# One chunk of a chunked scan: scaling moved to ScalarE, its transpose, copy and product cut by tile, and new order tables

## The chip, the cores and the metric

The kernel runs on the 8 cores of one Trainium2 chip. Each core computes two of the 16 batch elements, with no exchange between cores. The time is the device time in microseconds of the slowest core. A profiled execution is shown for the slowest core only.

## The reference, cut to what matters

A graph layer comes first (four masks from `adj`, masked sums of the normalised `x`, products with four weights, bias, residual). Then a feed-forward part is scanned 30 times over the same activations, and this is where the time goes:

```
def step(h, _):
    h = h + 0.01 * jnp.tanh(h)
    h = h * jax.nn.sigmoid(h)
    h = _layernorm(h, ln_w, ln_b)
    h = jnp.einsum('bsc,dc->bsd', h, W) + b
    return (h, None)
x, _ = jax.lax.scan(step, x, None, length=N_ITERS)      # N_ITERS = 30
```

Rows are independent of each other in this scan; the features are 128.

## The kernel before, in words

A core holds 2 x 512 rows of 128 features. They are cut into four chunks 0 to 3 of 256 rows: two tiles of 128 rows by 128 features each. Chunks 0 and 1 are the first batch element, chunks 2 and 3 the second, whose graph part ends some 10 us later. A chunk's step of the scan, with h in PSUM, is:

- tanh (ScalarE, ACT, L415) from h; u = h + 0.01 tanh (VectorE, DVE, L547)
- turn (TensorE, PE, L369): two transposes of u to PSUM; silu_T (ACT, L425): silu of the transposed u, to vT; product (PE, L378): two fp32 products of vT with the centred and scaled weight w2, into h
- beside that, silu (ACT, L420) of u to v; stats (DVE, L445) of both tiles; var (DVE L566 or GpSimd, POOL, L287); rstd (POOL, L291): a power of -0.5 on 128x2 numbers
- scale (DVE, L560): h times the per-row rstd, in place in PSUM; bias (PE, L387): adds the bias to h. Then the next step's tanh may start.

Each engine runs its instructions strictly in the order of its list in `ORDER`. An entry ("scale", 2, 2) stands for the stage, the chunk, and how many steps it is behind the loop's counter n: in pass n it handles step n - 2. `run_scan` goes over the list once for each n. Semaphores, one for each stage and chunk, make every stage wait for its inputs. So the four lists together set which instruction waits behind which. `VAR_ON_DVE` follows from the list: chunks 0 and 1 had their var on DVE, chunks 2 and 3 on POOL.

The eight PSUM banks hold h of the four chunks (banks 0, 1, 4, 5) and the transposed u (banks 2, 3, 6, 7).

Of the kernel before, what the change touches and what calls it, by code (L numbers as in the profile page):

```python
# [6 lines left out]
ACT = mybir.ActivationFunctionType  # L7
# [15 lines left out]

ORDER = {
    "act": (
        ("silu_T", 0, 1), ("silu", 3, 2), ("tanh", 1, 1), ("silu_T", 3, 2), ("tanh", 2, 1), ("silu", 1, 1),
        ("silu_T", 1, 1), ("silu", 2, 1), ("tanh", 0, 0), ("silu_T", 2, 1), ("tanh", 3, 1), ("silu", 0, 0),
    ),
    "dve": (
        ("stats", 0, 1), ("var", 0, 1), ("scale", 2, 2), ("stats", 3, 2), ("u", 1, 1), ("scale", 0, 1),  # L30
        ("u", 2, 1), ("stats", 1, 1), ("var", 1, 1), ("scale", 3, 2), ("stats", 2, 1), ("u", 0, 0),
        ("scale", 1, 1), ("u", 3, 1),
    ),
    "pe": (
        ("turn", 3, 2), ("product", 0, 1), ("bias", 2, 2), ("product", 3, 2), ("turn", 1, 1), ("turn", 2, 1),
        ("bias", 0, 1), ("product", 1, 1), ("bias", 3, 2), ("turn", 0, 0), ("product", 2, 1), ("bias", 1, 1),
    ),
    "pool": (
        ("var", 3, 2), ("rstd", 3, 2), ("rstd", 1, 1), ("var", 2, 1), ("rstd", 2, 1), ("rstd", 0, 0),
    ),  # L40
}

VAR_ON_DVE = tuple(c for stage, c, _ in ORDER["dve"] if stage == "var")
MOST_STEPS_BEHIND = max(behind for order in ORDER.values() for _, _, behind in order)
# [4 lines left out]
def build(nc, x, adj_t, gnn_weight, gnn_bias, ln_columns, ffn_w, ffn_b, units, out):  # L49
# [4 lines left out]
    P, B, T, D = x.shape  # L54
# [5 lines left out]
    TPC = 2  # L60
    CPB = T // TPC
    C = B * CPB
# [5 lines left out]
    with ExitStack() as ctx:  # L68
# [6 lines left out]
        def sems(name, n):  # L75
            return [sem(f"{name}_{i}") for i in range(n)]
# [47 lines left out]
        def bank(i, tiles):  # L124
            return psum[:, i, 0:tiles * D].rearrange("p (j d) -> p j d", d=D)

        h_ps = [bank(4 * (c // CPB) + c % CPB, TPC) for c in range(C)]
        uT_ps = [bank(4 * (c // CPB) + CPB + c % CPB, TPC) for c in range(C)]
        hT_ps = [psum[:, 4 + r, :] for r in range(R)]
        y_ps = [bank(2 + c, TPC) for c in range(C)]  # L130
        warm_ps = bank(7, T)
# [42 lines left out]
        s_rstd = sems("s_rstd", C)  # L174
        s_uT = sems("s_uT", C)
        s_vT = sems("s_vT", C)
        s_product = sems("s_product", C)
        s_scaled = sems("s_scaled", C)
        s_sum = sems("s_sum", C)
# [10 lines left out]
        def run_scan(engine, stages, first=()):  # L190


            for n in range(N_ITERS + 1 + MOST_STEPS_BEHIND):
                for name, c, behind in ORDER[engine]:
                    step = n - behind
                    if 0 <= step < N_ITERS + (name == "u") and not (step == 0 and c < CPB and name in first):
                        stages[name](c, step)
# [106 lines left out]
        @block.tensor  # L304
        def _(pe):
            def prepare_w2():

                pe.wait_ge(s_prep_dve, 1)
                nc.tensor.matmul(w2_ps, centre[:, :], wT_scaled[:, :], start=True, stop=True)
                nc.tensor.matmul(wlnb_ps, ln_col[:, 1:2], wT[:, :], start=True, stop=True).then_inc(s_prep_pe, 1)  # L310

            def sum_masks(b, half, r):

                if half == 0 and b >= 1:

                    pe.wait_ge(s_hT, (b - 1) * R + r + 1)
                pe.wait_ge(s_masks, (b * HALVES + half) * R + r + 1)
                for part_of_x, written in ((x_hi, s_hi), (x_lo, s_lo)):
                    pe.wait_ge(written, b * HALVES + half + 1)
                    for i in range(half * HT, (half + 1) * HT):  # L320
                        last = nc.tensor.matmul(hT_ps[r], part_of_x[:, b, i, :], masks[:, b, r, i, :],  # L321
                                                start=(i == 0 and part_of_x is x_hi),
                                                stop=(i == T - 1 and part_of_x is x_lo))
                if half == HALVES - 1:
                    last.then_inc(s_h_sum, 1)

            def times_weights(c, r):


                b = c // CPB  # L330
                pe.wait_ge(s_hT, b * R + r + 1)
                for t in range(TPC):
                    j = c % CPB * TPC + t
                    last = nc.tensor.matmul(y_ps[c][:, t, :], hT[:, b, r, j * P:(j + 1) * P], wg[:, r, :],  # L334
                                            start=(r == 0 and t == 0), stop=(r == R - 1 and t == TPC - 1))
                if r == R - 1:
                    last.then_inc(s_y, 1)


            pe.wait_ge(s_ones, 3)  # L340
            for _ in range(WARM_UP):
                nc.tensor.matmul(warm_ps, ones3[:, :], ones3[:, :].unsqueeze(1).broadcast_to([P, T, P]),
                                 start=True, stop=True)
            for r in range(R):
                sum_masks(0, 0, r)
            for r in range(R - 1):
                sum_masks(0, 1, r)
            prepare_w2()
            pe.wait_ge(s_wg, 16)
            for c in range(CPB):  # L350
                times_weights(c, 0)
            sum_masks(0, 1, R - 1)
            for c in range(CPB):
                for r in range(1, R):
                    times_weights(c, r)
            for half in range(HALVES):
                for r in range(R):
                    sum_masks(1, half, r)

            pe.wait_ge(s_hT, R + CPB)  # L360
            for c in range(CPB, C):
                for r in range(R):
                    times_weights(c, r)

            def step_turn(c, step):

                pe.wait_ge(s_u[c], step + 1)
                for t in range(TPC):
                    last = nc.tensor.transpose(uT_ps[c][:, t, :], u[:, c, t, :], ident[:, :])  # L369
                last.then_inc(s_uT[c], 1)  # L370

            def step_product(c, step):

                pe.wait_ge(s_vT[c], step + 1)
                if step == 0:
                    pe.wait_ge(s_prep_dve, 2)
                for t in range(TPC):
                    last = nc.tensor.matmul(h_ps[c][:, t, :], vT[:, c, t, :], w2[:, :],  # L378
                                            start=(t == 0), stop=(t == TPC - 1))
                last.then_inc(s_product[c], 1)  # L380

            def step_bias(c, step):

                pe.wait_ge(s_scaled[c], step + 1)
                if step == 0:
                    pe.wait_ge(s_bias3, 48)
                nc.tensor.matmul(h_ps[c], ones3[:, :], bias3[:, :].unsqueeze(1).broadcast_to([P, TPC, D]),  # L387
                                 start=False, stop=True, skip_group_check=True).then_inc(s_h[c], 1)

            run_scan("pe", {"turn": step_turn, "product": step_product, "bias": step_bias})  # L390

        @block.scalar
        def _(act):

            act.wait_ge(s_warm, 1)
            nc.scalar.activation(warm[:, :], warm[:, :], ACT.Silu).then_inc(s_warm, 1)

            def copy_h(b, r):

                act.wait_ge(s_h_sum, b * R + r + 1)  # L400
                nc.scalar.activation(hT[:, b, r, :], hT_ps[r], ACT.Identity,  # L401
                                     scale=1.0 / SPLIT_SCALE).then_inc(s_hT, 1)

            for r in range(R):
                copy_h(0, r)

            def step_tanh(c, step):

                if step == 0:
                    act.wait_ge(s_h0, c + 1)  # L410
                    src = h0[:, c]
                else:
                    act.wait_ge(s_h[c], step)
                    src = h_ps[c]
                nc.scalar.activation(tanh_out[:, c], src, ACT.Tanh).then_inc(s_tanh[c], 1)  # L415

            def step_silu(c, step):

                act.wait_ge(s_u[c], step + 1)
                nc.scalar.activation(v[:, c], u[:, c], ACT.Silu).then_inc(s_v[c], 1)  # L420

            def step_silu_T(c, step):

                act.wait_ge(s_uT[c], step + 1)
                nc.scalar.activation(vT[:, c], uT_ps[c], ACT.Silu).then_inc(s_vT[c], 1)  # L425

            for c in range(CPB):
                step_tanh(c, 0)
            for c in range(CPB):
                step_silu(c, 0)  # L430
            for r in range(R):
                copy_h(1, r)
            run_scan("act", {"tanh": step_tanh, "silu_T": step_silu_T, "silu": step_silu}, first=("tanh", "silu"))

        @block.vector
        def _(dve):
# [169 lines left out]
```

## Time and profile before

| | |
|---|---|
| median of 3 runs | 177.75 us (177.35 to 179.06) |
| the profiled execution | 178.08 us |
| its span, slowest core (core 5) | 176.2 us (cores 172.5 to 176.2) |
| busy share of DVE, PE, ACT, POOL | 88%, 83%, 72%, 63% |
| PE weight loads, busy share | 63% |
| mean granted TensorE clock of core 5 | 0.961 |

The span is from the first to the last instruction; 1.9 us of the time lie around it. The graph part fills about the first 37 us of it, the scan the rest. Each row of a timeline is one instruction with its start, its duration, engine, line, shapes and, in brackets, how long its engine had been idle before it and what ended that. Durations of neighbours on an engine overlap, so the distance of two starts is often less than a duration.

### The profile page before, as it was taken

Reading aid. Unit: us, or ns where it says so; the run is one execution under the profiler, and the core shown is the slowest. Engines: PE = TensorE matmul, PEld = TensorE weight load, DVE = VectorE, ACT = ScalarE, POOL = GpSimd, SP = SyncE. Lnnn points to the kernel's source line nnn. Section 1 sums busy time; section 2 is a strip of 40 time slices with the busy share of each in tenths; the row PEclk is TensorE's granted clock in tenths of the full one; section 3 lists DMA queues with packets and bytes.
Section 4 is the critical chain, followed back from the end, with each engine's and each line's share of the span. In section 5 each row is a group of like instructions: output and inputs, shape, how many; then the busy total and the mean of one; then the engine's idle time right before and its main releaser. Section 6 shows DMA issues by size and latency. Waiting matters only on the chain.

```text
span 176.2 us, 3226 instructions; the slowest of 8 cores (172.5 to 176.2 us)
## 1 busy us (share of the span) xinstructions
PE 147.0 (83%) x982; PEld 111.2 (63%) x982; DVE 154.6 (88%) x492; ACT 126.9 (72%) x370; POOL 111.6 (63%) x204
## 2 busy tenths in 40 slices
PE   6259999948888888888888888888888888888881
PEld 2013674938777777777777777777777777776650
DVE  3089996277999999999999999999999999999992
ACT  3000415246899999999999899999999999998960
POOL 4404595125777777777777677777777777776761
PEclk9957999996999999999999999999999999999996
DMA  5990000000000000000000000000000000000012
GB/s 66 146 219 31 0 2 0 4 0 0 4 4 0 0 0 6 0 0 0 0 4 2 2 0 4 0 0 0 0 6 0 0 4 4 0 0 2 0 33 89
DMA packets 2564, 2.77 MB, mean 16 GB/s; under 512 B 497, under 2 KB 1906, under 8 KB 2546
## 3 DMA queue, kind: packets, MB, share of 16 engines
q0 software_dynamic: 576, 1.05, 4.7%
q1 hardware_dynamic: 1970, 1.51, 2.8%
q8 instruction: 8, 0.13, 0.3%
q14 instruction: 10, 0.08, 0.2%
HBM read 3.08 MB, written 0.52 MB: 20 GB/s over the span
## 4 chain that ended last, share of the span: by engine, by line
DVE 69%; PE 16%; issue 6%; DMA 5%; POOL 1%; ACT 0%; POOLq 0%; DVEq 0%
DVE psum L560 28%; DVE stats L445 22%; DVE u L547 16%; PE psum L321 9%; DMA adjT<-adj_t 5%; PE psum L334 4%; DVE var L566 1%; PE psum L378 1%; PE psum L369 1%; POOL rstd L291 1%; PE psum L387 1%; ACT tanh_out L415 0%; POOLq L68 0%; POOL rstd L251 0%; DVE xn L463 0%
## 5 line engine op out<-in xcount | busy, mean ns | idle before, releaser
L291 POOL TENSOR_TENSOR rstd<-var,minus_half 128x2 f32<-128x2 f32 x120 | 83.7, 698 | 38.2 <-DVE var L566 33.2
L378 PE MATMUL psum<-w,vT 128*128 128x128 f32 x480 | 77.6, 285 | 0.5 <-ACT vT L425 0.5
L378 PEld LDWEIGHTS psum<-w,vT 128*128 128x128 f32 x480 | 63.8, 193 | 4.9 <-ACT vT L425 0.9
L369 PE MATMUL psum<-ident,u 128*128 128x128 f32 x240 | 49.8, 289 | 17.6 <-DVE u L547 17.6
L560 DVE TENSOR_TENSOR psum<-psum,rstd 128x256 f32<-128x256 f32 x120 | 51.6, 430 | 2.1 <-PE psum L378 0.8
L425 ACT ACTIVATE vT<-psum 128x256 f32<-128x256 f32 x120 | 45.9, 383 | 9.4 <-PE psum L369 3.5
L445 DVE BATCH_NORM_STATS2 stats<-v 128x6 f32<-128x256 f32 x120 | 51.0, 425 | 0.5 <-ACT v L420 0.5
L420 ACT ACTIVATE v<-u 128x256 f32<-128x256 f32 x120 | 49.5, 413 | 1.7 <-DVE u L547 1.6
L415 ACT ACTIVATE tanh_out<-psum 128x256 f32<-128x256 f32 x116 | 44.3, 382 | 7.7 <-PE psum L387 6.6
L547 DVE SCALAR_TENSOR_TENSOR u<-tanh_out,psum 128x256 f32<-128x256 f32 x116 | 47.3, 408 | 0.3 <-ACT tanh_out L415 0.2
L369 PEld LDWEIGHTS psum<-ident,u 128*128 128x128 f32 x240 | 27.2, 142 | 31.0 <-DVE u L547 30.6
L387 PE MATMUL psum<-bias,ones 128*128 128x256 bf16 x120 | 33.7, 281 | 1.7 <-DVE psum L560 1.7
L401 ACT ACTIVATE hT<-psum 128x512 f32<-128x512 f32 x8 | 4.6, 594 | 18.5 <-PE psum L321 18.5
L387 PEld LDWEIGHTS psum<-bias,ones 128*128 128x128 bf16 x120 | 11.8, 98 | 7.0 <-DVE psum L560 2.7
L287 POOL TENSOR_SCALAR var<-stats 128x2 f32<-128x2 f32 x60 | 13.1, 218 | 4.1 <-DVE stats L445 4.1
L321 PE MATMUL psum<-masks,x_hi 128*128 128x512 f16 x32 | 10.9, 425 | 5.2 <-DVE x_hi L468 5.2
L566 DVE TENSOR_SCALAR var<-stats 128x2 f32<-128x2 f32 x60 | 10.2, 170 | 2.1
L321 PE MATMUL psum<-masks,x_lo 128*128 128x512 f16 x32 | 10.7, 420 | 0.0
L480 DVE TENSOR_SCALAR masks<-adjT 128x1024 f16<-128x1024 bf16 x16 | 5.7, 414 | 5.2 <-DMA adjT<-adj_t 5.2
L321 PEld LDWEIGHTS psum<-masks,x_hi 128*128 128x128 f16 x32 | 3.3, 106 | 9.9 <-DVE masks L480 6.3
L245 POOL TENSOR_TENSOR rstd<-var,minus_half 128x2 f32<-128x2 f32 x4 | 2.8, 704 | 10.7 <-DVE var L450 10.7
L334 PEld LDWEIGHTS psum<-wg,hT 128*128 128x128 f32 x64 | 7.6, 192 | 0.5 <-issue 0.2
(41 smaller groups left out, 54.8 us busy)
## 6 DMA issues: line engine op xcount, KB each, us to landing
adjT<-adj_t POOLq DMA_DIRECT2D x4, 256.0 KB, 8.7
x<-x SPq DMA_DIRECT2D x4, 128.0 KB, 5.5
out<-x SPq DMA_DIRECT2D x4, 128.0 KB, 1.9
wg<-gnn_weight SPq DMA_DIRECT2D x1, 256.0 KB, 8.6
ident<-units SPq DMA_DIRECT2D x1, 64.0 KB, 8.0
wT<-ffn_w SPq DMA_DIRECT2D x1, 64.0 KB
gnn_bias_rows<-gnn_bias SPq DMA_DIRECT2D x1, 64.0 KB, 8.8
bias<-part SPq DMA_DIRECT2D x3, 0.2 KB, 1.7
```

Of the source, the lines that this page charges most:

```text
L291: nc.gpsimd.tensor_tensor(rstd[:, c], var[:, c], minus_half[:, 0:TPC], ALU.pow)\
L321: last = nc.tensor.matmul(hT_ps[r], part_of_x[:, b, i, :], masks[:, b, r, i, :], start=(i == 0 and part_of_x is x_hi), stop=(i == T - 1 an ...
L334: last = nc.tensor.matmul(y_ps[c][:, t, :], hT[:, b, r, j * P:(j + 1) * P], wg[:, r, :], start=(r == 0 and t == 0), stop=(r == R - 1 and t ...
L369: last = nc.tensor.transpose(uT_ps[c][:, t, :], u[:, c, t, :], ident[:, :])
L378: last = nc.tensor.matmul(h_ps[c][:, t, :], vT[:, c, t, :], w2[:, :], start=(t == 0), stop=(t == TPC - 1))
L387: nc.tensor.matmul(h_ps[c], ones3[:, :], bias3[:, :].unsqueeze(1).broadcast_to([P, TPC, D]), start=False, stop=True, skip_group_check=True ...
L415: nc.scalar.activation(tanh_out[:, c], src, ACT.Tanh).then_inc(s_tanh[c], 1)
L420: nc.scalar.activation(v[:, c], u[:, c], ACT.Silu).then_inc(s_v[c], 1)
L425: nc.scalar.activation(vT[:, c], uT_ps[c], ACT.Silu).then_inc(s_vT[c], 1)
L445: return nc.vector.bn_stats(st.rearrange("p t s -> p (t s)"), src.rearrange("p t d -> p d t"))
L547: nc.vector.scalar_tensor_tensor(out=u[:, c], in0=tanh_out[:, c], scalar=TANH_SHARE, in1=h0[:, c] if step == 0 else h_ps[c], op0=ALU.mult, ...
L560: nc.vector.tensor_tensor(h_ps[c], h_ps[c], over_features(rstd[:, c]), ALU.mult)\
```

## The change: chunk 2 goes another way, and all lists are new

- Chunk 2's scaling is done by ACT: one activation (Identity) for each of its two tiles, with the tile's rstd as a per-row pointer scale, in place in PSUM. It waits for both products and for rstd. DVE has three scalings a step, not four.
- Chunk 2's turn, copy and product go by tile: PE transposes v (so after silu, not u), one tile at a time (turn_1, turn_0), into two banks; ACT copies each tile of 128x128 to vT (copy_1, copy_0) in place of silu_T; PE multiplies tile 1 first, then tile 0 (product_1, product_0).
- The transposed u of chunk 3 moves from bank 7 to the upper half of bank 5, as banks 6 and 7 hold chunk 2's tiles.
- All four lists are new. By them var of chunks 3 and 0 is on DVE, that of chunks 1 and 2 on POOL. No var stands right behind its own stats on DVE.

```diff
     "act": (
-        ("silu_T", 0, 1), ("silu", 3, 2), ("tanh", 1, 1), ("silu_T", 3, 2), ("tanh", 2, 1), ("silu", 1, 1),
-        ("silu_T", 1, 1), ("silu", 2, 1), ("tanh", 0, 0), ("silu_T", 2, 1), ("tanh", 3, 1), ("silu", 0, 0),
+        ("copy_0", 2, 2), ("silu_T", 3, 2), ("tanh", 1, 1), ("silu", 0, 1), ("scale", 2, 2), ("silu", 1, 1),
+        ("silu_T", 0, 1), ("tanh", 2, 1), ("tanh", 3, 1), ("silu_T", 1, 1), ("silu", 2, 1), ("silu", 3, 1),
+        ("copy_1", 2, 1), ("tanh", 0, 0),
     ),
     "dve": (
-        ("stats", 0, 1), ("var", 0, 1), ("scale", 2, 2), ("stats", 3, 2), ("u", 1, 1), ("scale", 0, 1),
-        ("u", 2, 1), ("stats", 1, 1), ("var", 1, 1), ("scale", 3, 2), ("stats", 2, 1), ("u", 0, 0),
-        ("scale", 1, 1), ("u", 3, 1),
+        ("u", 2, 1), ("u", 3, 1), ("scale", 0, 1), ("stats", 2, 1), ("scale", 1, 1), ("stats", 3, 1),
+        ("u", 0, 0), ("var", 3, 1), ("u", 1, 0), ("stats", 0, 0), ("scale", 3, 1), ("var", 0, 0),
+        ("stats", 1, 0),
     ),
     "pe": (
-        ("turn", 3, 2), ("product", 0, 1), ("bias", 2, 2), ("product", 3, 2), ("turn", 1, 1), ("turn", 2, 1),
-        ("bias", 0, 1), ("product", 1, 1), ("bias", 3, 2), ("turn", 0, 0), ("product", 2, 1), ("bias", 1, 1),
+        ("product", 3, 2), ("turn", 0, 1), ("bias", 2, 2), ("bias", 3, 2), ("turn", 1, 1), ("product", 0, 1),
+        ("product", 1, 1), ("turn_1", 2, 1), ("bias", 0, 1), ("turn_0", 2, 1), ("turn", 3, 1), ("bias", 1, 1),
+        ("product_1", 2, 1), ("product_0", 2, 1),
     ),
     "pool": (
-        ("var", 3, 2), ("rstd", 3, 2), ("rstd", 1, 1), ("var", 2, 1), ("rstd", 2, 1), ("rstd", 0, 0),
+        ("rstd", 3, 2), ("rstd", 0, 1), ("var", 1, 1), ("rstd", 1, 1), ("var", 2, 1), ("rstd", 2, 1),
     ),
...
-        uT_ps = [bank(4 * (c // CPB) + CPB + c % CPB, TPC) for c in range(C)]
+        uT_ps = [bank(4 * (c // CPB) + CPB + c % CPB, TPC) for c in range(C - 1)]
+        uT_ps.append(psum[:, 5, TPC * D:2 * TPC * D].rearrange("p (j d) -> p j d", d=D))
+        vT_tile_ps = [psum[:, 6, 0:D], psum[:, 7, 0:D]]
...
+            def turn_tile(t):
+                def step_turn_tile(c, step):
+
+                    pe.wait_ge(s_v[c], step + 1)
+                    nc.tensor.transpose(vT_tile_ps[t], v[:, c, t, :], ident[:, :]).then_inc(s_vT_ps[t], 1)
+                return step_turn_tile
+
+            def product_tile(t, first, last):
+                def step_product_tile(c, step):
+
+                    pe.wait_ge(s_vT_tile[t], step + 1)
+                    if step == 0:
+                        pe.wait_ge(s_prep_dve, 2)
+                    nc.tensor.matmul(h_ps[c][:, t, :], vT[:, c, t, :], w2[:, :], start=first, stop=last)\
+                        .then_inc(s_product_tile[t], 1)
+                return step_product_tile
...
+            def copy_tile(t):
+                def step_copy_tile(c, step):
+
+                    act.wait_ge(s_vT_ps[t], step + 1)
+                    nc.scalar.activation(vT[:, c, t], vT_tile_ps[t], ACT.Identity).then_inc(s_vT_tile[t], 1)
+                return step_copy_tile
+
+            def step_scale(c, step):
+
+                for t in range(TPC):
+                    act.wait_ge(s_product_tile[t], step + 1)
+                act.wait_ge(s_rstd[c], step + 1)
+                for t in range(TPC):
+                    last = nc.scalar.activation(h_ps[c][:, t], h_ps[c][:, t], ACT.Identity, scale=rstd[:, c, t:t + 1])
+                last.then_inc(s_scaled[c], 1)
```

## Rows read from the trace of the kernel before

**Rows 1.** The page, part 4: shares of the chain that ended last, by engine.

```profile
DVE 69%; PE 16%; issue 6%; DMA 5%; POOL 1%; ACT 0%; POOLq 0%; DVEq 0%
```

**Rows 2.** Timeline of DVE, 99.87 to 104.28: start us, us, engine, line, operation.

```profile
99.87 0.17 DVE L566 TENSOR_SCALAR var<-stats 128x2 f32<-128x2 f32 x1
99.95 0.43 DVE L560 TENSOR_TENSOR psum<-psum,rstd 128x256 f32<-128x256 f32 x1
100.29 0.42 DVE L445 BATCH_NORM_STATS2 stats<-v 128x6 f32<-128x256 f32 x1
100.63 0.40 DVE L547 SCALAR_TENSOR_TENSOR u<-tanh_out,psum 128x256 f32<-128x256 f32 x1
100.95 0.42 DVE L560 TENSOR_TENSOR psum<-psum,rstd 128x256 f32<-128x256 f32 x1
...
101.61 0.43 DVE L445 BATCH_NORM_STATS2 stats<-v 128x6 f32<-128x256 f32 x1
102.08 0.17 DVE L566 TENSOR_SCALAR var<-stats 128x2 f32<-128x2 f32 x1
...
104.28 0.17 DVE L566 TENSOR_SCALAR var<-stats 128x2 f32<-128x2 f32 x1
```

**Rows 3.** Timeline of POOL in the same stretch.

```profile
100.12 0.69 POOL L291 TENSOR_TENSOR rstd<-var,minus_half 128x2 f32<-128x2 f32 x1 [0.51 <-DVE var L566]
100.80 0.22 POOL L287 TENSOR_SCALAR var<-stats 128x2 f32<-128x2 f32 x1
101.10 0.71 POOL L291 TENSOR_TENSOR rstd<-var,minus_half 128x2 f32<-128x2 f32 x1
```

**Rows 4.** Timeline of all engines, the scan's last rstd, scaling and sum.

```profile
171.71 0.71 POOL L291 TENSOR_TENSOR rstd<-var,minus_half 128x2 f32<-128x2 f32 x1
172.52 0.43 DVE L560 TENSOR_TENSOR psum<-psum,rstd 128x256 f32<-128x256 f32 x1 [0.55 <-POOL rstd L291]
...
173.44 0.43 DVE L543 TENSOR_TENSOR x<-psum,x 128x256 f32<-128x256 f32 x1 [0.49 <-PE psum L387]
```

**Rows 5.** Timeline of all engines, 104.02 to 104.85.

```profile
104.02 0.27 PE L387 MATMUL psum<-bias,ones 128*128 128x256 bf16 x1
...
104.05 0.41 ACT L420 ACTIVATE v<-u 128x256 f32<-128x256 f32 x1
104.13 0.38 PE L369 MATMUL psum<-ident,u 128*128 128x128 f32 x2
...
104.34 0.61 PE L378 MATMUL psum<-w,vT 128*128 128x128 f32 x4
104.36 0.38 ACT L415 ACTIVATE tanh_out<-psum 128x256 f32<-128x256 f32 x1
104.36 0.43 DVE L560 TENSOR_TENSOR psum<-psum,rstd 128x256 f32<-128x256 f32 x1
...
104.62 0.39 ACT L425 ACTIVATE vT<-psum 128x256 f32<-128x256 f32 x1
...
104.85 0.28 PE L387 MATMUL psum<-bias,ones 128*128 128x256 bf16 x1
```

**Rows 6.** Timeline of all engines: two places where the second really waited.

```profile
43.19 0.38 ACT L415 ACTIVATE tanh_out<-psum 128x256 f32<-128x256 f32 x1 [0.67 <-PE psum L387]
...
43.61 0.42 DVE L547 SCALAR_TENSOR_TENSOR u<-tanh_out,psum 128x256 f32<-128x256 f32 x1 [0.18 <-ACT tanh_out L415]
...
170.87 0.38 ACT L425 ACTIVATE vT<-psum 128x256 f32<-128x256 f32 x1
...
171.30 0.71 PE L378 MATMUL psum<-w,vT 128*128 128x128 f32 x4
```

**Rows 7.** The page, part 5: ACT's copies of 512 columns (busy us, mean ns, idle before).

```profile
L401 ACT ACTIVATE hT<-psum 128x512 f32<-128x512 f32 x8 | 4.6, 594 | 18.5 <-PE psum L321 18.5
```

**Rows 8.** Timeline of DVE at the scan's start: h and first scaling of chunk 3.

```profile
37.13 0.60 DVE L498 TENSOR_SCALAR h<-x,st,rstd 128x128 f32<-128x128 f32 x2 [0.32 <-POOL rstd L251]
...
44.49 0.43 DVE L560 TENSOR_TENSOR psum<-psum,rstd 128x256 f32<-128x256 f32 x1
```

More of the change, by code:

```diff
@@ L25 @@
     "act": (
-        ("silu_T", 0, 1), ("silu", 3, 2), ("tanh", 1, 1), ("silu_T", 3, 2), ("tanh", 2, 1), ("silu", 1, 1),
-        ("silu_T", 1, 1), ("silu", 2, 1), ("tanh", 0, 0), ("silu_T", 2, 1), ("tanh", 3, 1), ("silu", 0, 0),
+        ("copy_0", 2, 2), ("silu_T", 3, 2), ("tanh", 1, 1), ("silu", 0, 1), ("scale", 2, 2), ("silu", 1, 1),
+        ("silu_T", 0, 1), ("tanh", 2, 1), ("tanh", 3, 1), ("silu_T", 1, 1), ("silu", 2, 1), ("silu", 3, 1),
+        ("copy_1", 2, 1), ("tanh", 0, 0),
     ),
     "dve": (
-        ("stats", 0, 1), ("var", 0, 1), ("scale", 2, 2), ("stats", 3, 2), ("u", 1, 1), ("scale", 0, 1),
-        ("u", 2, 1), ("stats", 1, 1), ("var", 1, 1), ("scale", 3, 2), ("stats", 2, 1), ("u", 0, 0),
-        ("scale", 1, 1), ("u", 3, 1),
+        ("u", 2, 1), ("u", 3, 1), ("scale", 0, 1), ("stats", 2, 1), ("scale", 1, 1), ("stats", 3, 1),
+        ("u", 0, 0), ("var", 3, 1), ("u", 1, 0), ("stats", 0, 0), ("scale", 3, 1), ("var", 0, 0),
+        ("stats", 1, 0),
     ),
     "pe": (
-        ("turn", 3, 2), ("product", 0, 1), ("bias", 2, 2), ("product", 3, 2), ("turn", 1, 1), ("turn", 2, 1),
-        ("bias", 0, 1), ("product", 1, 1), ("bias", 3, 2), ("turn", 0, 0), ("product", 2, 1), ("bias", 1, 1),
+        ("product", 3, 2), ("turn", 0, 1), ("bias", 2, 2), ("bias", 3, 2), ("turn", 1, 1), ("product", 0, 1),
+        ("product", 1, 1), ("turn_1", 2, 1), ("bias", 0, 1), ("turn_0", 2, 1), ("turn", 3, 1), ("bias", 1, 1),
+        ("product_1", 2, 1), ("product_0", 2, 1),
     ),
     "pool": (
-        ("var", 3, 2), ("rstd", 3, 2), ("rstd", 1, 1), ("var", 2, 1), ("rstd", 2, 1), ("rstd", 0, 0),
+        ("rstd", 3, 2), ("rstd", 0, 1), ("var", 1, 1), ("rstd", 1, 1), ("var", 2, 1), ("rstd", 2, 1),
     ),
 }
+BY_TILE = 2
+PRODUCT_FIRST = 1
 VAR_ON_DVE = tuple(c for stage, c, _ in ORDER["dve"] if stage == "var")
@@ L176, in build @@
         s_vT = sems("s_vT", C)
+        s_vT_ps = sems("s_vT_ps", TPC)
+        s_vT_tile = sems("s_vT_tile", TPC)
+        s_product_tile = sems("s_product_tile", TPC)
         s_product = sems("s_product", C)
@@ L388, in step_bias @@
                                  start=False, stop=True, skip_group_check=True).then_inc(s_h[c], 1)
-            run_scan("pe", {"turn": step_turn, "product": step_product, "bias": step_bias})
+            run_scan("pe", {"turn": step_turn, "product": step_product, "turn_0": turn_tile(0),
+                            "turn_1": turn_tile(1), "product_0": product_tile(0, PRODUCT_FIRST == 0, PRODUCT_FIRST == 1),
+                            "product_1": product_tile(1, PRODUCT_FIRST == 1, PRODUCT_FIRST == 0), "bias": step_bias})
         @block.scalar
@@ L432, in _ @@
                 copy_h(1, r)
-            run_scan("act", {"tanh": step_tanh, "silu_T": step_silu_T, "silu": step_silu}, first=("tanh", "silu"))
+            run_scan("act", {"tanh": step_tanh, "silu_T": step_silu_T, "silu": step_silu,
+                             "copy_0": copy_tile(0), "copy_1": copy_tile(1), "scale": step_scale}, first=("tanh", "silu"))
         @block.vector
```

## The prediction

> **What bounds the kernel now.** I read the chain of waits first: it is on VectorE (DVE) for 69% of the span [rows 1]. Then DVE's timeline inside the scan, for the reason [rows 2]. Its records last 0.40 to 0.43 us, but the next one starts 0.32 to 0.34 us later: starts are the currency. Scaling to statistics is 0.34, statistics to u 0.34, u to scaling 0.32, statistics to their own var 0.47, var to the next 0.08. From one var of chunk 0 (99.87) to the next (104.28) is one step of all four chunks: 4.41 us without a gap. So DVE sets the pace, and ScalarE (ACT), TensorE (PE) and GpSimd (POOL) follow with small gaps. Third, I read what one engine's start costs the next one where it really waited, since that is what decides once DVE has room:
> - A var on DVE to its rstd on POOL is 0.25 us; that rstd to the next var on POOL 0.68; that var to its own rstd 0.30 [rows 3].
> - rstd to the scaling that waits for it: 171.71 to 172.52, 0.81 us, which is the 0.71 of the rstd and 0.10 behind its end [rows 4]. An rstd that starts after a wait lasts 0.69 [rows 3], which makes 0.79.
> - Scaling to bias 0.49, bias to a turn behind it 0.11, turn to silu_T 0.49, product to the next on PE 0.51, silu to tanh 0.31, tanh to silu_T 0.26 [rows 5].
> - tanh to u 0.42, silu_T to product 0.43 [rows 6].
>
> **The change, part by part.**
>
> *DVE.* One of four scalings leaves (0.34), and neither var stands right behind its own statistics (2 x 0.13, from 0.47 against 0.34): 4.41 - 0.34 - 0.26 = 3.81 us of work in a step. Were DVE still the bound, 29 steps would give 17 us. That takes every other wait as hidden, so they must be looked at.
>
> *ACT.* It gains two copies and two scalings of 128 columns. A 512-column activation is 0.594 us [rows 7], a 256-column one 0.38 [rows 5], so 128 columns are worth 0.11 and a 128-column one takes 0.27 - 0.11 = 0.16 of issue. Sum: 4 tanh at 0.28, 4 silu at 0.31, 3 silu_T at 0.28, 4 small ones at 0.16 = 3.84 us. No row before has an activation with a per-row pointer. From below nothing excludes a hair less than 0.16, as it writes PSUM; from above, two that overlap nothing take 0.38 each as a full one does, 0.76 against my 0.32. I take 0.32, as the nearest rows (plain activations that read PSUM) overlap their successor. Behind the new wait (products of both tiles, rstd of chunk 2) stand silu of chunk 1, silu_T of chunk 0 and tanh of chunk 2.
>
> The Trainium skill (ScalarE: Activation LUTs, "What ACT_TABLE_LOAD costs") says that each [128,1] pointer operand adds about 93 ns to an activation with constants. Its plain price for 512 columns, 0.61 us, agrees with the 0.594 here; the pointer itself no row shows. By the page the two scalings would take 0.51 and not 0.32; the dearest ring through them, below, would come to 4.41, and the sum would stay.
>
> *PE.* Same passes: chunk 2's turn and product are cut in two, nothing is added. A turn takes 0.21 and a product 0.51 behind their neighbours, a bias 0.11 [rows 5]: 4 x 0.83 = 3.3 us, under the others. I cost the cut at nothing; PE's gaps of 1 us per step cover it.
>
> *The new order.* Each engine takes its list strictly in turn, so the lists close rings: chains of starts that end at the same instruction one step later. The step can't be shorter than any ring. I added up those that alternate between engines. **Ring A, DVE and POOL**: scaling 3 -> var 0 on DVE (0.34) -> rstd 0 (0.25) -> var 1 on POOL (0.68) -> rstd 1 (0.30) -> scaling 1 (0.81) -> statistics 3 (0.34) -> u 0 (0.34) -> var 3 (0.32) -> rstd 3 (0.25) -> scaling 3 (0.79) = **4.42 us**. Every link is a position in the new DVE and POOL tables, and the "behind" numbers add to one step. Two waits for an rstd lie in it, with DVE idle in both; before there was one short POOL stretch between each var and its scaling, just covered by four DVE instructions [rows 2, 3]. **Ring B, ACT and PE**: tanh 0 -> copy_0 (0.26) -> silu_T 3 (0.16) -> tanh 1 (0.27) -> u 1 (0.42) -> statistics 0 (0.33) -> scaling 3 (0.34) -> bias 3 (0.49) -> turn 1 (0.11) -> silu_T 1 (0.49) -> product 1 (0.43) -> turn_1 of chunk 2 (0.51) -> copy_1 (0.35, half the turn's passes) -> tanh 0 (0.16) = **4.32 us**. **Ring C**, through ACT's scaling: tanh 0 to silu_T 1 on ACT alone (2.77 by the prices above), product 1 (0.43), turn_1 (0.51), copy_1 (0.35), tanh 0 (0.16) = 4.22. Ring A is the longest: 4.42 for 4.41. The 0.6 us taken off DVE come back as its waits for POOL.
>
> *The ends.* Before, chunk 3's scaling ran a full list late: its first is at 44.49 [rows 8], its last at 172.52 [rows 4], 128.0 us for 29 steps. In the new lists chunks 2 and 3 come first. Their start: h of chunk 3 is written from 37.13 for 0.60 [rows 8]; tanh 3 37.8; u 3 38.2; silu_T 1, in the list behind tanh 3, 38.1; product 1 38.5, done 39.3 (39.6 at PE's lower clock); scaling 1, statistics 3, bias 0, tanh 0, u 0 40.5; var 3 and rstd 3 41.2; then scaling 3 near 42.0, with 0.2 for slow PE passes 42.2. That is 2.3 us sooner. What follows the last scaling (bias, sum, store) stays as before, 176.2 - 172.52 = 3.7 us. Loads, graph part and stores are untouched; SP and POOL's loads are not moved past anything.
>
> *Sum.* 42.2 + 29 x 4.42 (128.2) + 0.4 (pauses that before's shorter last step hid) + 3.7 = 174.5 us of span; with the 1.9 us around it 176.4, against 178.08 of the profiled run, which lies 0.33 above the median of 177.75. So **176.1 us**. A link's error of 0.01 to 0.02 over ten links puts the step at 4.36 to 4.48, 174.3 to 178 us. About 1%, 1.8 us, is what a measurement of this kernel can tell from no change.
>
> **Rivals.**
> - *R1, the POOL waits are cheaper.* Speaks for it: rstd to scaling was blocked only in the scan's end, where the engines are idle; in the steady part the 0.83 between them [rows 2, 3] may be DVE's own queue. With 0.75 twice ring A is 4.32, no more than ring B: 29 x 0.10 = 2.9 less, 173.2; if B's links are short as well, 172.4.
> - *R2, slower: ScalarE's per-row scaling holds the queue.* Place: the two scalings ahead of silu 1. Ring C is 4.22, so it decides from 0.20 us more than my 0.32 for the pair. If neither overlaps its neighbour (0.27 + 0.05 each, 0.64), C is 4.54: 29 x 0.12 = 3.5 more, 179.6. At the upper bound 0.76 it is 4.66, 183. Against it: activations here overlap [rows 5].
> - *R3, the early start isn't worth anything.* PE's clock, or chunk 1 waiting behind tanh 3, eats the 2.3 us: 178.4.
> - *R4, DVE's relief arrives whole.* POOL's work is off the path and the step falls to ACT's sum, 3.84: 29 x 0.57 = 16.5 less, 160. For it: DVE is gapless now. Against it: ring A needs only the tables.
>
> **How the numbers follow.** Ring A as summed 0.50 (of it 0.20 faster, 0.27 the same, 0.03 slower, since 176.1 lies at the bound), R1 0.20 and R4 0.05 faster, R3 0.10 the same, R2 0.15 (0.13 slower, 0.02 same). Faster 0.45, same 0.39, slower 0.16. The range takes in R1 and R2 without its upper bound: 172.4 to 180.2.
>
> **What would show it.** In the timeline of DVE: 13 instructions a step, a start of 4.42 us later for the same one, gaps ahead of scaling 1 and scaling 3, both ended by POOL's rstd, some 0.6 us together. In the waits: DVE scaling on rstd 15 us or more in the scan, where it was 0.8. In the chain: POOL from 1% to a third. First scaling of chunk 3 near 42. Wrong if these gaps end at PE or ACT (B or C), if the small scalings start more than 0.26 apart (R2), or if DVE has none (R4).

## The result and the profile after

The changed kernel takes 176.28 us (median of 20 runs, 175.51 to 176.92) against 177.9 us of the kernel before beside it (20 runs). The ratio is 0.9905, 95% interval 0.9887 to 0.9923: about 1% faster. Its profiled execution has a span of 173.9 us where it was 176.2. The forecast was 176.1.

The chain of waits of the changed kernel, by engine and by line (the page, part 4). It answers to [rows 1]:

```profile
ACT 51%; PE 31%; issue 6%; DVE 5%; DMA 5%; POOL 1%; POOLq 0%; DVEq 0%
```

VectorE has left the chain (69% to 5%). The timeline of VectorE, one step from var of chunk 0 to the next var of chunk 0, answers to [rows 2]:

```profile
104.51 0.16 DVE L612 TENSOR_SCALAR var<-stats 128x2 f32<-128x2 f32 x1
...
106.52 0.43 DVE L606 TENSOR_TENSOR psum<-psum,rstd 128x256 f32<-128x256 f32 x1
106.86 0.42 DVE L491 BATCH_NORM_STATS2 stats<-v 128x6 f32<-128x256 f32 x1
107.20 0.41 DVE L593 SCALAR_TENSOR_TENSOR u<-tanh_out,psum 128x256 f32<-128x256 f32 x1
107.52 0.17 DVE L612 TENSOR_SCALAR var<-stats 128x2 f32<-128x2 f32 x1
107.85 0.42 DVE L593 SCALAR_TENSOR_TENSOR u<-tanh_out,psum 128x256 f32<-128x256 f32 x1 [0.17 <-ACT tanh_out L444]
108.19 0.42 DVE L491 BATCH_NORM_STATS2 stats<-v 128x6 f32<-128x256 f32 x1
108.56 0.43 DVE L606 TENSOR_TENSOR psum<-psum,rstd 128x256 f32<-128x256 f32 x1
108.90 0.16 DVE L612 TENSOR_SCALAR var<-stats 128x2 f32<-128x2 f32 x1
```

GpSimd in the same step, answering to [rows 3]:

```profile
104.75 0.69 POOL L301 TENSOR_TENSOR rstd<-var,minus_half 128x2 f32<-128x2 f32 x1 [1.03 <-DVE var L612]
105.41 0.22 POOL L297 TENSOR_SCALAR var<-stats 128x2 f32<-128x2 f32 x1
105.71 0.71 POOL L301 TENSOR_TENSOR rstd<-var,minus_half 128x2 f32<-128x2 f32 x1
...
107.76 0.69 POOL L301 TENSOR_TENSOR rstd<-var,minus_half 128x2 f32<-128x2 f32 x1 [0.18 <-DVE var L612]
```

A step is 108.90 - 104.51 = 4.39 us, where it was 4.41: VectorE lost 0.6 us of work a step and 0.02 us came of it. Ring A of the prediction can be followed through both listings, link by link: var 0 104.51, rstd 0 104.75, var 1 105.41, rstd 1 105.71, scaling 1 106.52 (0.81, as summed), statistics 3 106.86, u 0 107.20, var 3 107.52, rstd 3 107.76, scaling 3 108.56 (0.80), var 0 108.90. No link has slack beyond a hundredth or two, and the sum is 4.39 for the 4.42 forecast.

But the profile's own chain of waits follows another ring, over the same step. Its pieces in order of time (start us, us, what; L455 is a copy, L470 silu_T, L449 silu, L464 the two scalings, L405 a product, L386 turn_1):

```profile
106.55 0.28 ACT vT L455
106.82 0.27 ACT tanh_out L444
107.10 0.17 ACT vT L455
107.27 0.28 ACT vT L470
107.54 0.14 ACT tanh_out L444
107.68 0.43 ACT v L449
108.12 0.49 ACT psum L464 x2
108.61 0.33 ACT v L449
108.94 0.28 ACT vT L470
109.21 0.55 ACT tanh_out L444 x2
109.76 0.28 ACT vT L470
...
110.09 0.71 PE psum L405 x4
110.80 0.12 PE psum L386
...
110.94 0.28 ACT vT L455
```

This is ring C: copy_1, tanh 0, copy_0, silu_T 3, tanh 1, silu 0, the two scalings, silu 1, silu_T 0, tanh 2, tanh 3, silu_T 1, product 1, turn_1, and copy_1 again, 110.94 - 106.55 = 4.39 us. The prediction had 4.22 for it. Two rings have the same length, and a chain that follows the last release at each step names only one of them.

**Where the 2.3 us of span came from.** First and last scaling of chunk 3 in the changed kernel, answering to [rows 8] and [rows 4]:

```profile
36.89 0.60 DVE L544 TENSOR_SCALAR h<-x,st,rstd 128x128 f32<-128x128 f32 x2 [0.32 <-POOL rstd L261]
...
41.69 0.43 DVE L606 TENSOR_TENSOR psum<-psum,rstd 128x256 f32<-128x256 f32 x1 [0.50 <-PE psum L405]
...
170.46 0.43 DVE L606 TENSOR_TENSOR psum<-psum,rstd 128x256 f32<-128x256 f32 x1 [0.56 <-POOL rstd L301]
```

The first lies at 41.69 where it was 44.49: 2.80 us sooner (0.24 of it because h was ready sooner). The last is 128.77 us behind it, where it was 128.03: 0.74 us *more* for 29 steps. The rest of the span is 3.44 where it was 3.68. -2.80 + 0.74 - 0.24 = -2.30. The whole gain, and more, is the scan's beginning. It shows on all eight cores of the two profiled executions: from h of chunk 3 (its record in VectorE's timeline) to its first scaling it was 6.1 to 7.4 us and is 4.2 to 5.3. In the kernel before, the rstd for that scaling was ready 1.1 us before it started, and the scaling followed the var of chunk 1 (44.41) with no idle time: it waited for its turn in the list.

```profile
42.65 0.71 POOL L291 TENSOR_TENSOR rstd<-var,minus_half 128x2 f32<-128x2 f32 x1
```

How much of the early start is due to the new lists and how much to chunk 2's other way was not tested separately.

The 29 steps take longer although nearly each takes 4.39 to 4.40. First, there are pauses: the only waits in VectorE's timeline that are put down to "issue", which is time in which the engine waited for nothing that the profile shows. First of the changed kernel, then of the kernel before:

```profile
68.65 0.43 DVE L606 TENSOR_TENSOR psum<-psum,rstd 128x256 f32<-128x256 f32 x1 [0.24 <-issue]
104.17 0.43 DVE L606 TENSOR_TENSOR psum<-psum,rstd 128x256 f32<-128x256 f32 x1 [0.27 <-issue]
139.69 0.43 DVE L606 TENSOR_TENSOR psum<-psum,rstd 128x256 f32<-128x256 f32 x1 [0.27 <-issue]
```

```profile
97.75 0.43 DVE L560 TENSOR_TENSOR psum<-psum,rstd 128x256 f32<-128x256 f32 x1 [0.27 <-issue]
160.78 0.43 DVE L560 TENSOR_TENSOR psum<-psum,rstd 128x256 f32<-128x256 f32 x1 [0.23 <-issue]
```

In the changed kernel they are 35.5 us apart, eight steps, always ahead of scaling 3, which lies in ring A. The steps that hold them last 4.74 to 4.75 us: three times 0.35. The kernel before had two such steps (4.77 and 4.72). So pauses explain 0.35 of the 0.74 us. The rest is at the two ends, in the second scaling of chunk 3 of the changed kernel and the last but one of the kernel before:

```profile
46.32 0.42 DVE L606 TENSOR_TENSOR psum<-psum,rstd 128x256 f32<-128x256 f32 x1
```

```profile
168.60 0.43 DVE L560 TENSOR_TENSOR psum<-psum,rstd 128x256 f32<-128x256 f32 x1
```

The changed kernel's first step is 4.63 (46.32 - 41.69), 0.23 more than the others; the last one before was 3.92 (172.52 - 168.60), 0.49 less than the others. Against that, each of the 29 steps is some 0.01 us shorter than before, 0.3 in all: 0.35 + 0.23 + 0.49 - 0.3 comes to the 0.74 within the rounding.

### The profile page after: what moved, and what is told of

It reads as the page before. It is cut to its first block, busy times and chain, and to the rows that moved or that the text cites. A ratio compares the mean times of both kernels' runs of the same rounds, so it can differ in the third digit from the quotient of the medians.

```text
span 173.9 us, 3287 instructions; the slowest of 8 cores (172.0 to 173.9 us)
## 1 busy us (share of the span) xinstructions
PE 151.2 (87%) x982; PEld 112.2 (65%) x982; DVE 146.7 (84%) x462; ACT 132.8 (76%) x460; POOL 111.2 (64%) x204
## 3 DMA queue, kind: packets, MB, share of 16 engines
q0 software_dynamic: 576, 1.05, 4.6%
## 4 chain that ended last, share of the span: by engine, by line
ACT 51%; PE 31%; issue 6%; DVE 5%; DMA 5%; POOL 1%; POOLq 0%; DVEq 0%
ACT tanh_out L444 16%; ACT vT L470 13%; PE psum L405 13%; PE psum L331 9%; ACT psum L464 9%; ACT vT L455 7%; ACT v L449 6%; DMA adjT<-adj_t 5%; PE psum L344 4%; PE psum L386 2%; PE psum L414 1%; DVE psum L606 1%; DVE u L593 1%; PE psum L379 1%; DVE stats L491 1%
## 5 line engine op out<-in xcount | busy, mean ns | idle before, releaser
L301 POOL TENSOR_TENSOR rstd<-var,minus_half 128x2 f32<-128x2 f32 x120 | 83.9, 699 | 31.8 <-DVE var L612 24.3
L405 PE MATMUL psum<-w,vT 128*128 128x128 f32 x360 | 60.2, 290 | 5.2 <-ACT vT L470 2.2
L405 PEld LDWEIGHTS psum<-w,vT 128*128 128x128 f32 x360 | 47.6, 192 | 11.1 <-ACT vT L470 11.1
L449 ACT ACTIVATE v<-u 128x256 f32<-128x256 f32 x120 | 49.6, 435 | 0.2 <-DVE u L593 0.2
L606 DVE TENSOR_TENSOR psum<-psum,rstd 128x256 f32<-128x256 f32 x90 | 38.7, 430 | 1.9 <-issue 0.8
L470 ACT ACTIVATE vT<-psum 128x256 f32<-128x256 f32 x90 | 37.0, 411 | 3.5 <-PE psum L379 3.5
L379 PE MATMUL psum<-ident,u 128*128 128x128 f32 x180 | 34.7, 276 | 0.0
L379 PEld LDWEIGHTS psum<-ident,u 128*128 128x128 f32 x180 | 22.9, 143 | 0.0
L455 ACT ACTIVATE vT<-psum 128x128 f32<-128x128 f32 x60 | 16.8, 280 | 7.0 <-PE psum L386 7.0
L395 PE MATMUL psum<-w,vT 128*128 128x128 f32 x120 | 21.6, 302 | 0.0
L464 ACT ACTIVATE psum<-psum,rstd 128x128 f32<-128x128 f32 x60 | 18.9, 377 | 0.5 <-PE psum L395 0.4
L395 PEld LDWEIGHTS psum<-w,vT 128*128 128x128 f32 x120 | 18.5, 196 | 0.7
L386 PE MATMUL psum<-ident,v 128*128 128x128 f32 x60 | 14.7, 273 | 0.0
```

What stands on the lines that cost most here:

```text
L301: nc.gpsimd.tensor_tensor(rstd[:, c], var[:, c], minus_half[:, 0:TPC], ALU.pow)\
L606: nc.vector.tensor_tensor(h_ps[c], h_ps[c], over_features(rstd[:, c]), ALU.mult)\
```

## Experiments

All ratios are to the kernel before in the same session. e1 to e4 ran in one session, e5, e6 and n60 in a second, e7 and e8 in a third, each on another chip; differences in us from the changed kernel's 176.28 go across them and are good to a few tenths. Theories of what sets the step: 1, the ring through VectorE and GpSimd (A) alone sets the step; 2, the ring through ScalarE and TensorE (C) alone; 3, both have one length; 4, VectorE still binds.

**e1: ring A shortened.**

```diff
-        ("stats", 1, 0),
+        ("stats", 1, 0), ("var", 1, 0),
...
-        ("rstd", 3, 2), ("rstd", 0, 1), ("var", 1, 1), ("rstd", 1, 1), ("var", 2, 1), ("rstd", 2, 1),
+        ("rstd", 3, 2), ("rstd", 0, 1), ("rstd", 1, 1), ("var", 2, 1), ("rstd", 2, 1),
```

> The var of chunk 1 moves from GpSimd to VectorE, right behind its statistics; nothing else changes. This takes about 0.30 us out of the VectorE-GpSimd ring (4.39 us in the changed kernel's trace) and adds a start of 0.08 and a hold of 0.13 to VectorE, which has room. Theory 1 (that ring alone sets the step): the step falls to the next ring, about 4.32, 29 x 0.07 = 2 us less than the changed kernel, ratio to before 0.979. Theory 2 (the ring through ScalarE's scaling alone sets it, the GpSimd waits only follow): no change, ratio 0.990. Theory 3 (both rings are of one length, near 4.39): under 1 us less, ratio 0.986 to 0.990, and the waits for rstd on VectorE are gone.

Measured 175.14 us, ratio 0.9848 (0.9809 to 0.9886), 1.1 us less than the changed kernel. The step in its timeline of VectorE (var of chunk 3 to the next):

```profile
120.16 0.16 DVE L612 TENSOR_SCALAR var<-stats 128x2 f32<-128x2 f32 x1
...
124.56 0.16 DVE L612 TENSOR_SCALAR var<-stats 128x2 f32<-128x2 f32 x1
```

4.40 us: the step did not fall, so something else of the same length holds it (against theory 1). The 1.1 us have another source: no step of 4.75 us is left in this trace. e7 takes that up.

**e2: ring C shortened.** The scaling of chunk 2 uses a constant; this leaves the division by the standard deviation out for that chunk.

```diff
-                    last = nc.scalar.activation(h_ps[c][:, t], h_ps[c][:, t], ACT.Identity, scale=rstd[:, c, t:t + 1])
+                    last = nc.scalar.activation(h_ps[c][:, t], h_ps[c][:, t], ACT.Identity, scale=0.1)
```

> ScalarE's scaling of chunk 2 uses a constant in place of the per-row pointer, so the layer norm's division is left out for that chunk; its waits stay. Each of the two activations should fall from 0.377 to about 0.28 us and the ring through ScalarE by 0.17 to 0.19. Theory 1 (GpSimd ring alone): no change, ratio 0.990. Theory 2 (ScalarE ring alone): 0.07 to 0.18 us a step, 2 to 5 us less, ratio 0.962 to 0.979. Theory 3 (both of one length): under 1 us less, 0.986 to 0.990.

Measured 176.35 us, ratio 0.9905 (0.9874 to 0.9936): no change, against theory 2. Its steps are 4.38 to 4.40 us and three of 4.74 to 4.76, as in the changed kernel. The price of the pointer is in the groups of ScalarE between 60 and 160 us (busy us, mean ns, idle before), first of the changed kernel, then of e2:

```profile
L464 ACT ACTIVATE psum<-psum,rstd 128x128 f32<-128x128 f32 x44 | 13.9, 380 | 0.0
L455 ACT ACTIVATE vT<-psum 128x128 f32<-128x128 f32 x45 | 12.6, 280 | 5.3 <-PE psum L386 5.3
```

```profile
L464 ACT ACTIVATE psum<-psum 128x128 f32<-128x128 f32 x44 | 10.5, 296 | 0.0
```

380 against 296 ns for the same shape: 84 ns for one pointer. The Trainium skill (ScalarE: Activation LUTs, "What ACT_TABLE_LOAD costs") says about 93 ns; the trace agrees within 10%.

**e3: both edits together** (so the same division is left out).

> Both edits of the two kernels before together (constant scale for chunk 2, so that chunk's division is left out; var of chunk 1 on VectorE). Theory 1: as e1 alone, 0.979. Theory 2: as e2 alone. Theory 3 (two rings of one length): only this one of the three gains clearly, to the third ring near 4.30, 29 x 0.09 = 2.6 us, ratio 0.976.

Measured 174.45 us, ratio 0.9811 (0.9772 to 0.985). Its timeline of VectorE, var of chunk 3 to the next:

```profile
119.82 0.19 DVE L612 TENSOR_SCALAR var<-stats 128x2 f32<-128x2 f32 x1
...
124.17 0.18 DVE L612 TENSOR_SCALAR var<-stats 128x2 f32<-128x2 f32 x1
```

4.35 us: only with both rings shortened does the step fall. Theory 3 holds. The gain is 0.04 us a step and not the 0.09 expected, since a third ring stands at 4.35, and it is ring B (forecast 4.32): between 60 and 160 us TensorE now waits for a scaling of VectorE ahead of the bias in every step, 23 times, against 3 times in the changed kernel. That link, scaling 3 to bias 3, is in B and in neither A nor C.

```profile
PE psum L414 <- DVE psum L606: 5.3, 23, 0.3
```

**e4 and e5: each ring lengthened by itself.** e4 adds a GpSimd operation ahead of var 1, e5 a ScalarE activation behind the scalings:

```diff
+                if c == 1:
+                    nc.gpsimd.tensor_scalar(spare[:, :], minus_half[:, 0:TPC], 1.0, None, ALU.add)
                 nc.gpsimd.tensor_scalar(var[:, c], stats[:, c, :, 2], D * EPS, None, ALU.add).then_inc(s_var[c], 1)
```

> One more GpSimd operation on 128x2 numbers (about 0.22 us) ahead of the var of chunk 1, written to a spare tile; all else as in the changed kernel. It lengthens only the VectorE-GpSimd ring. If that ring has no slack (theories 1 and 3): 0.22 us a step, 29 x 0.22 = 6.4 us more, ratio 1.026. If it has slack (theory 2): less by 29 times that slack, down to no change.

Measured 186.86 us, ratio 1.0516 (1.0475 to 1.0557): 10.6 us more, not 6.4. Two steps of the timeline of VectorE and the GpSimd piece of one:

```profile
121.77 0.43 DVE L609 TENSOR_TENSOR psum<-psum,rstd 128x256 f32<-128x256 f32 x1 [0.42 <-POOL rstd L304]
...
126.54 0.43 DVE L609 TENSOR_TENSOR psum<-psum,rstd 128x256 f32<-128x256 f32 x1 [0.42 <-POOL rstd L304]
```

```profile
124.38 0.69 POOL L304 TENSOR_TENSOR rstd<-var,minus_half 128x2 f32<-128x2 f32 x1 [0.68 <-DVE var L615]
125.15 0.22 POOL L299 TENSOR_SCALAR spare<-minus_half 128x2 f32<-128x2 f32 x1
125.43 0.21 POOL L300 TENSOR_SCALAR var<-stats 128x2 f32<-128x2 f32 x1
```

From rstd 0 to var 1 it is now 1.05 us where it was 0.66: the added operation costs 0.39 in the ring, more than its 0.22 record. The step is 4.77, longer by 0.38, and 29 x 0.38 = 11.0 us is near the 10.6 measured. So ring A has no slack, and here VectorE's waits for rstd are visible as the prediction had wanted them in the changed kernel.

```diff
                 last.then_inc(s_scaled[c], 1)
+                nc.scalar.activation(spare[:, :], ident[:, :], ACT.Identity)
```

> One more 128-column ScalarE activation behind chunk 2's scaling, from one SBUF tile to a spare one; all else as in the changed kernel. Two rings of one length (4.40): it lengthens the ScalarE ring by its issue of 0.17 to 0.20, so 29 x 0.17 to 0.20 = 5 to 6 us more, ratio 1.02 to 1.025. If only the GpSimd ring bound and the ScalarE ring had slack, less by 29 times that slack.

Measured 181.32 us, ratio 1.0207 (1.0151 to 1.0263): 5.0 us more. In its timeline of ScalarE:

```profile
120.03 0.63 ACT L465 ACTIVATE psum<-psum,rstd 128x128 f32<-128x128 f32 x2
120.53 0.36 ACT L467 ACTIVATE spare<-ident 128x128 f32<-128x128 f32 x1
120.73 0.46 ACT L450 ACTIVATE v<-u 128x256 f32<-128x256 f32 x1
...
124.63 0.63 ACT L465 ACTIVATE psum<-psum,rstd 128x128 f32<-128x128 f32 x2
```

The added one takes 0.20 us of issue and the step is 4.60, longer by 0.20. Ring C has no slack either. That it is 5.0 us and not 29 x 0.20 = 5.8 fits the pauses: they lie in ring A, which is now 0.20 shorter than C, so the three steps with a pause last 4.74 to 4.76 here too, only 0.15 above the others, and the step behind each is 0.05 shorter.

**e6: work added to VectorE only.**

```diff
                 nc.vector.tensor_scalar(var[:, c], stats[:, c, :, 2], D * EPS, None, ALU.add).then_inc(s_var[c], 1)
+                if c == 3:
+                    nc.vector.tensor_tensor(spare[:, :], ident[:, :], centre[:, :], ALU.add)
```

> One more VectorE addition of 128x128 numbers (some 0.2 us of issue) behind the var of chunk 3, to a spare tile. VectorE waits 0.3 us for ScalarE's tanh of chunk 1 right behind that place. If VectorE's freed time is idle time between two other rings: no change from the changed kernel, ratio 0.990 (0.986 to 0.994). If VectorE still bound the step: 29 x 0.2 = 5.8 us more, ratio 1.023.

Measured 175.59 us, ratio 0.9866 (0.9833 to 0.9899). More work and not slower: VectorE doesn't bind (against theory 4). Its steps are 4.38 to 4.42 us and one of 4.46; like in e1, none is of 4.75.

**n60: 60 steps in place of 30**, for both kernels (`N_ITERS = 60`, so the output is that of twice the steps). A gain at the beginning stays, a gain in the step doubles.

> The kernel before with 60 steps in place of 30 (so the output is that of twice the steps). With the 4.41 us of a step in its trace and a pause of 0.35 about every eleventh step: 178 + 30 x 4.41 + 1.0 = 311.3 us. It is the reference for the changed kernel with 60 steps.

> The changed kernel with 60 steps in place of 30. If the change's gain lies at the scan's start alone (a step of 4.40 against 4.41, chunk 3's first scaling at 41.69 against 44.49), the difference to the kernel before with 60 steps stays what it is with 30, 1.6 us, at most 2.2: about 309.5 us. If each step had become shorter by a thirtieth of the gain (0.055 us), the difference doubles to 3.3 us: about 308.0.

Measured 309.67 us for before (309.47 to 310.25) and 309.72 for after (309.33 to 310.48). The kernel before took 1.6 us less than expected; the changed kernel came close to the 309.5 of its expectation, but not for its reason, as the difference of 1.6 us that was to stay is gone. The timeline of VectorE in the changed kernel with 60 steps has seven waits on "issue", the first and the last:

```profile
69.65 0.43 DVE L606 TENSOR_TENSOR psum<-psum,rstd 128x256 f32<-128x256 f32 x1 [0.29 <-issue]
...
282.82 0.43 DVE L606 TENSOR_TENSOR psum<-psum,rstd 128x256 f32<-128x256 f32 x1 [0.28 <-issue]
```

Again every eighth step, 35.5 us apart, 0.36 us each. The kernel before with 60 steps has two such steps. The 30 further steps cost the changed kernel four pauses, 1.4 us, and the kernel before none.

**e7 and e8: only a wait without effect is added**, ahead of u of chunk 0, once with 30 and once with 60 steps.

```diff
+                if c == 0 and step > 0:
+                    dve.wait_ge(s_stats[c], step)
                 dve.wait_ge(s_tanh[c], step + 1)
```

> Only a wait without effect is added to VectorE ahead of u of chunk 0 (for the statistics of its own last step, long done); no work changes, rings stay at 4.40. In the changed kernel a pause of 0.36 us that no engine causes stands ahead of scaling 3 in every eighth step, three in all; in the kernels with one more VectorE instruction a step there is none. If the pause hangs on where the instruction count of a step falls, it is gone here too: 3 x 0.36 = 1.1 us less than the changed kernel, about 175.2, ratio 0.984. If those kernels gained by what they did to the rings, there is no change here: 176.3, ratio 0.990.

> The same added wait with 60 steps in place of 30 (so the output is that of twice the steps). The changed kernel with 60 steps has seven such pauses in its trace: if they hang on the instruction count, 7 x 0.36 = 2.5 us less than its 309.7, about 307.2. Otherwise 309.7.

e7: 175.69 us, ratio 0.9858 (0.9831 to 0.9885), 0.6 us less than the changed kernel where 1.1 was expected; all its steps but one (4.47) are 4.39 to 4.41. Within the profiled executions it is clearer: from the first to the last scaling of chunk 3 it takes 127.8 to 128.1 us on the eight cores, and the changed kernel 128.3 to 128.8. e8: 307.55 us (307.33 to 308.15), 2.2 us less than the 309.72 without the wait, expected 2.5; one step of 4.76 is left. Its pause stands at another place, ahead of u of chunk 0, the instruction that got the added wait (the row behind it is var of chunk 3):

```profile
199.71 0.42 DVE L595 SCALAR_TENSOR_TENSOR u<-tanh_out,psum 128x256 f32<-128x256 f32 x1 [0.27 <-issue]
200.05 0.16 DVE L614 TENSOR_SCALAR var<-stats 128x2 f32<-128x2 f32 x1
```

So the pause hangs on VectorE's list and not on work. One more entry a step in it, be it a var (e1), an addition (e6) or an empty wait (e7, e8), removes nearly all of them; e2, e4 and e5, which leave VectorE's list as it is, keep all three. And with the pauses out of the way the gain on the kernel before is 2.1 us with 60 steps (307.55 against 309.67, two chips) and 2.2 to 2.7 with 30 (175.69 against 177.9, and 178.43 in its own session): it does not grow with the steps, as a gain at the beginning should.

e1 is the best kernel with the full computation, 175.14 us.

## Why the prediction was right, and where not

- *The time and its parts.* 176.1 forecast, 176.28 measured. The parts held: step 4.42 against 4.39; first scaling of chunk 3 at 42.2 against 41.69; from it to the last one 128.6 against 128.77; the end 3.7 against 3.44. That the total is so near is in part luck: the start was 0.5 us too late, 29 steps of 4.42 where most took 4.39 to 4.40 are 0.7 too much, the end 0.26 too long, and against these stand 0.65 too little for pauses and 0.2 for the slower first step. The span came out 0.6 us too long (174.5 against 173.9), and the profiled execution (175.68) happened to lie 0.6 below the median.
- *Ring A bounds: right, but not alone.* e2 shows that nothing is gained while it stands, e4 that it has no slack. That it was the only one at this length was wrong: e1 and e5 show ring C beside it.
- *The mis-sized term: ScalarE's pair of scalings.* I took 0.32 us of issue from plain activations; it is 0.49 to 0.50 in the timeline and the chain. Each pointer costs 84 ns (e2), and ring C is 4.39 and not 4.22. The price in the Trainium skill (ScalarE: Activation LUTs, "What ACT_TABLE_LOAD costs"), with 4.41 for that ring, was nearer than my row. R2, the slower rival, had the right mechanism; it decides from 0.20 us more than 0.32 and got 0.18, so it took the ring's slack and no time.
- *R1* (shorter waits for rstd) is refuted: 0.81 and 0.80 us in the steady part, as in [rows 4]. *R4* is refuted by e6 and by the 4.39. *R3* is refuted by 41.69.
- *What would show it: mostly wrong.* I expected gaps ahead of scalings 1 and 3 of 0.6 us together, 15 us of waits for rstd and POOL with a third of the chain. The waits ended by rstd are 0.6 us in all and POOL has 1% of the chain. The reason is in how such lines are read: statistics to scaling 1 is 0.45 us from start to start and not 0.34, but the records overlap, so the 0.11 waited there shows no idle time. The rest of VectorE's spare time goes to waits for ScalarE's tanh: ahead of u 1 (0.33 from start to start behind var 3, where a var alone costs 0.08) and at u 2 and u 3 (0.15 to 0.2), in a step of ring A's length. A tight ring does not need long waits; the starts show it, the idle times do not.
- *Pauses.* I allowed 0.4 us for them. They cost 3 x 0.35, and 7 x 0.36 with 60 steps, where the four further ones took back 1.4 us of the gain. With 30 steps they are one cause of three that made the 29 steps longer than before; the shorter last step before, which the 0.4 was for, is 0.49.

## What to carry to other kernels

Where each engine has a fixed list, cost a new list by its rings: add starts, not durations, from each instruction back to itself one step later. Taking work off the busiest engine is worth only the distance to the next ring; before tuning that ring, shorten it alone and the runner-up alone, as two of one length hide each other. Separate what a change does once from what it does in every step, by running it with another number of steps; here pauses in every eighth step hid the answer until they were out of the way.

## What the hardware showed beyond that

- A pause of 0.35 us of VectorE, put down to no engine, came every eighth step at one place of the list, with 13 instructions and 3 second waits in a step; with one more entry of any kind it was gone but for single cases. What makes it was not isolated; its place in the instruction stream is the guess. For it: all pauses seen stand ahead of an instruction with two waits. Counting each second wait as an entry of its own, the changed kernel has 16 entries a step and a pause every 128 (eight steps); the kernel before has 18, and its two pauses (97.75 ahead of scaling 3, 160.78 ahead of scaling 1, 14.2 steps apart) are 256 entries apart. Against it: the same count puts one pause ahead of a scaling 1 of e1, where the trace has 0.05 us more than usual (66.01 to 66.40, elsewhere 0.34). The profile's DMA queues for instructions moved nothing from 68 to 69, from 103 to 104.5 and from 139 to 140 us, around the three pauses.
- A per-row pointer scale cost a 128-column activation 84 ns (380 against 296), all of it in the distance to the next start.
- A GpSimd operation with a record of 0.22 us took 0.39 us of its queue between an rstd and the var behind it.
